# Output stage of an attention and feed-forward kernel: 1 MB |w| blocks, root first, and no block end before the feed-forward

### What does this kernel compute?

```
x = x + attention(layernorm(x)) @ w_o        # 16 heads, causal, latent q and kv
gamma_i = mean(|w_i|);  q(w) = clip(round(w / (gamma + 1e-8)), -1, 1)
x1 = layernorm(x) @ q(w1).T ;  x2 = layernorm(x) @ q(w2).T
x = x + (sigmoid(x1) * x2) @ q(w3).T         # w1, w2: 5632 x 2048, w3: 2048 x 5632
```

### What was edited?

The |w| chunks of the output stage become 43 whole blocks of 1 MB (128 x 2048), one in tile 0 and three in tiles 1 to 14, in three buffers of their own, loaded from GpSimd's queue. ScalarE takes the root of tile n-1 first in tile n, ahead of the blocks, and spreads the blocks around its other two steps. The blocks "e0" and "ffn" are gone: every engine's program runs on from the output stage into the feed-forward. The sums end in tile 14, and the thresholds, the first weight loads, the first signs and the first operand sums are placed among the steps of tile 15. Buffers of the feed-forward lie at other addresses, with waits of their own in its first windows.

```diff
-ABS_OUT = 6
+NBIG = 43
     for n in range(15):
-        out[n] = list(range(c, c + ABS_OUT))
-        c += ABS_OUT
+        k = 1 if n == 0 else 3
+        out[n] = list(range(c, c + 2 * k, 2))
+        c += 2 * k
...
+    bw = [sb("bw0", 2048, F32, at=gb_at)[0],
+          sb("bw1", 2048, F32, at=p_at + 8448)[0],
+          sb("bw2", 2048, F32, at=p_at + 16640)[0]]
...
             for n in range(NT):
                 t = TILES[n]
-                for c in out_c[ABS_OUT * n:ABS_OUT * n + ABS_OUT]:
-                    gload(c)
+                if n == NT - 2:
+                    ffn.first_loads(e, (0,))
+                elif n == NT - 1:
+                    ffn.first_loads(e, (1, 2))
...
+            for k, c in enumerate(BIG):          # gpsimd
+                if k == 0:
+                    e.wait_ge(s_ga, N_ATT)
+                elif k == 1:
+                    e.wait_ge(s_pv, 128)
+                    e.wait_ge(s_pt[1], 16 * 43)
+                    e.wait_ge(s_pt[2], 16 * 42)
+                elif k >= 3:
+                    e.wait_ge(s_bg, k - 2)
+                e.dma_start(bw[k % 3][:, :], big_src(c)
+                            ).then_inc(s_bw[k % 3], 16)
+            ffn.gpsimd(e)
...
-            ln_transpose(NT - 1)
+            ffn.tensor(e, lambda: ln_transpose(NT - 1))
...
-            for n in range(NT):                  # scalar
-                chunks = OUT_ABS.get(n, [])
-                if 1 <= n and n + 1 < NT:
+            for n in range(NT - 1):
+                chunks = OUT_ABS.get(n, [])
+                if n >= 1:
+                    outsqrt(n - 1)
+                for c in chunks[:1]:
+                    bigsum(c)
+                if n >= 1:
                     e.wait_ge(s_tt, 4 + 2 * n)
                     e.activation(ot[(n + 1) % 3][:, 1024:2048], ...
-                for c in chunks[:3]:
-                    absum(c)
+                for c in chunks[1:2]:
+                    bigsum(c)
                 if n >= 1:
                     ln_evac(n - 1)
-                for c in chunks[3:]:
-                    absum(c)
-                e.wait_ge(s_ob, n + 1)
-                ... Sqrt ...
-            ln_evac(NT - 1)
+                for c in chunks[2:]:
+                    bigsum(c)
+            outsqrt(NT - 2)
+            ffn.scalar(e, lambda: ln_evac(NT - 2), lambda: outsqrt(NT - 1),
+                       lambda: ln_evac(NT - 1))
...
-    with nc.Block("e0") as blk: ...
-    _emit_ffn(...)                               # with nc.Block("ffn")
...
+            add15(0)                             # vector, feed-forward
+            e.wait_ge(out["gm"], 1)
+            ... thresholds ...
+            add15(1)
+            evac14()
+            wadd_b(0)
+            e.wait_ge(out["xw"][0], 64)
+            sum1(0)
+            e.wait_ge(out["sp"], 112)
+            e.wait_ge(out["la"], 15)
             tsum(0, 0, T1v, B12, B11)
+            add15(2)
+            wadd_a(0)
+            e.wait_ge(out["lt"], 30)
+            sum2(0)
+            add15(3)
+            stats15()
+            tsum(0, 1, T2v, B22, T1v)
+            norm15()
+            sum3(0)
             tsum(0, 0, T3v, B22, B12)
-            tsum(0, 1, T2v, B22, T1v)
-            wadd_b(0)
-            sum1(0)
-            wadd_a(0)
-            sum2(0)
-            sum3(0)
+            evac15()
             tsum(0, 3, T4v, B21, T2v)
```

More of the change, by code:

```diff
@@ L36, in _chunk_schedule @@
     c = 0
-    lat, att, out = {}, {}, {}
+    att, out = {}, {}
     for s in range(NS):
@@ L42, in _chunk_schedule @@
     for n in range(15):
-        out[n] = list(range(c, c + ABS_OUT))
-        c += ABS_OUT
-    return lat, att, out, c
-LAT_ABS, ATT_ABS, OUT_ABS, N_EARLY = _chunk_schedule()
+        k = 1 if n == 0 else 3
+        out[n] = list(range(c, c + 2 * k, 2))
+        c += 2 * k
+    return att, out, c
+ATT_ABS, OUT_ABS, N_EARLY = _chunk_schedule()
+N_ATT = sum(len(v) for v in ATT_ABS.values())
+BIG = [c for n in range(15) for c in OUT_ABS[n]]
+assert len(BIG) == NBIG
 def _b_slot(h, i):
@@ L150, in build @@
     sin_sb, sin_at = sb("sin_sb", 2048, F32)
[L151 to L160, removed]
     epr, opr, eo_at = [], [], []
@@ L172, in build @@
     rt = [sb(f"rt{i}", 512, F32)[0] for i in range(2)]
+    qn, kn, qr, vv, hd_at = [], [], [], [], []
+    for i in range(2):
+        t, at = sb(f"qn{i}", 2048, BF16)
+        qn.append(t)
+        hd_at.append(at)
+        kn.append(sb(f"kn{i}", 2048, BF16)[0])
+        t, at = sb(f"qr{i}", 2048, BF16)
+        qr.append(t)
+        hd_at.append(at)
+        vv.append(sb(f"v{i}", NT * VW, BF16)[0])
     P0, p_at = sb("P0", PW, BF16)
-    P1, p1_at = sb("P1", PW, BF16)
-    P2, p2_at = sb("P2", PW, BF16)
-    P = [P0, P1, P2]
+    P = [P0, sb("P1", PW, BF16)[0], sb("P2", PW, BF16)[0]]
     PT = [sb(f"PT{i}", PW, BF16)[0] for i in range(3)]
@@ L201, in build @@
     ot = [sb(f"ot{i}", 2048, BF16, at=wh_at + 4096 * i)[0] for i in range(3)]
-    lo = [sb("lo0", 2048, F16, at=p2_at)[0], sb("lo1", 2048, F16, at=p_at)[0]]
-    idn16, _ = sb("idn16", 128, F16, at=p1_at)
+    lo = [sb(f"lo{i}", 2048, F16, at=p_at + 4096 * i)[0] for i in range(2)]
+    idn16, _ = sb("idn16", 128, F16, at=p_at + 8192)
+    bw = [sb("bw0", 2048, F32, at=gb_at)[0],
+          sb("bw1", 2048, F32, at=p_at + 8448)[0],
+          sb("bw2", 2048, F32, at=p_at + 16640)[0]]
     ps = nc.alloc_psum_tensor("ps", [128, 4096], F32)
@@ L238, in build @@
     s_ga = sem("ga")
+    s_bw = [sem(f"bw{i}") for i in range(3)]
+    s_bg = sem("big")
     s_sa, s_sd2 = sem("slot_act"), sem("slot_dve")
@@ L253, in build, with big_src @@
     s_lt, s_la, s_lv = sem("ln_pe"), sem("ln_act"), sem("ln_dve")
-    s_sp = sem("x_hat_out")
+    s_sp, s_sp8 = sem("x_hat_out"), sem("x_hat_out8")
+    s_gs, s_gm = sem("w_sum"), sem("w_total")
+    def big_src(c):
+        m, r, _ = CHUNKS[c]
+        return w_hbm[m].ap()[r * 128:(r + 1) * 128, :]
     def chunk_src(c):
@@ L259, in chunk_src @@
                              hf * 1024:(hf + 1) * 1024]
+    ffn = _ffn(nc, BB, bb_at, ffn_at, gb_at, hd_at, p_at, gpart, onesr, tcol,
+               stat, ps, w_hbm, xnew_hbm, xh_hbm, y_hbm, chunk_src,
+               dict(xw=s_xw, on=s_on, sp=s_sp, sp8=s_sp8, bg=s_bg, lt=s_lt,
+                    lv=s_lv, la=s_la, ad=s_ad, wp=s_wp, gm=s_gm))
     with nc.Block("main") as blk:
@@ L326, in _ @@
             xoload(3)
-            for c in OUT_ABS[0][0:2]:
-                gload(c)
-            out_c = [c for n in range(15) for c in OUT_ABS[n]][2:]
             def spill(n):
@@ L348, in _ @@
                     xoload(n + 3)
+            ffn.first_loads(e, (3,))
             spill(NT - 1)
-            for i in range(4):
-                e.wait_ge(s_xw[i], 64)
+            ffn.sync(e)
         @blk.gpsimd
@@ L702, in _ @@
                                            4 + hf).then_inc(s_tt, 1)
-                    if q == 2 and n >= 1:
+                    if q == 0 and n == NT - 1:
+                        e.wait_ge(s_gs, 1)
+                        e.matmul(ps[:, 4 * 512:4 * 512 + 2], onesr[:, :],
+                                 stat[:, 0:2], start=True, stop=True
+                                 ).then_inc(s_gm, 1)
+                    if q == (1 if n == NT - 1 else 2) and n >= 1:
                         ln_transpose(n - 1)
@@ L802, in ln_evac, with bigsum, outsqrt @@
                              ).then_inc(s_la, 1)
[L804 to L816 removed]
+            def bigsum(c):
+                k = BIG.index(c)
+                e.wait_ge(s_bw[k % 3], 16 * (k // 3 + 1))
+                e.activation(bw[k % 3][:, :], bw[k % 3][:, :], AF.Abs,
+                             accum_out=gpart[:, c:c + 1]).then_inc(s_bg, 1)
+            def outsqrt(n):
                 e.wait_ge(s_ob, n + 1)
@@ L1014, in _, with outadd @@
             ot_head(3)
-            def outadd(n):
+            def outadd(n, qs=range(4)):
                 e.wait_ge(s_xo[n % 4], 16 * (n // 4 + 1))
-                for q in range(4):
+                for q in qs:
                     c = slice(q * 512, (q + 1) * 512)
@@ L1029, in outadd, with outstats @@
                                       ).then_inc(s_tv, 1)
-                    if q == 2 and n >= 1:
+                    if q == 2 and 1 <= n < NT - 1:
                         ln_evac(n - 1)
-            def outnorm(n):
+            def outstats(n):
                 c = 60 + 2 * (n % 2)
@@ L1043, in outnorm @@
                           ).then_inc(s_ob, 1)
+            def outnorm(n):
+                c = 60 + 2 * (n % 2)
                 e.wait_ge(s_os, n + 1)
@@ L1059, in outnorm @@
                                 ).then_inc(s_on, 1)
-            for n in range(NT):
+            for n in range(NT - 1):
                 outadd(n)
@@ L1065, in _ @@
                     oevac(NS - 1)
-                outnorm(n)
[L1067 to L1091, removed]
+                outstats(n)
+                if n == NT - 2:
+                    e.wait_ge(s_bg, NBIG)
```

(176 more changed lines are left out.)

22 lines of the change are left out of this document (13 added, 9 removed).

### What does the profiler show before the change?

One profiled execution on the slowest core, in us unless ns is written; L12 is line 12 of the kernel. 1 busy time (PEld: TensorE's weight loads), 2 busy tenths in 40 slices (PEclk: granted clock), 3 DMA queues, 4 the chain that ended last, 5 costly groups with the idle time before them and its releaser, 6 DMA issues.

```text
span 3201.2 us, 47125 instructions; the slowest of 8 cores (3170.2 to 3201.2 us)
## 1 busy us (share of the span) xinstructions
PE 2786.1 (87%) x15812; PEld 1348.4 (42%) x15812; DVE 1802.2 (56%) x2638; ACT 1863.4 (58%) x1936; POOL 260.4 (8%) x308
## 2 busy tenths in 40 slices
PE   3878988988776766748998999999989999999999
PEld 2444545544343333323443434444434444444444
DVE  4646767777553223337777777422257777772221
ACT  1225666666551433337777777755557777776553
POOL 0013122222110000000000000111000000001110
PEclk9999999999887888879999999999999999999999
DMA  9427999999997777767776766776545545546662
GB/s 214 129 47 151 191 175 176 175 185 177 171 177 139 225 212 216 216 197 230 237 242 232 241 233 218 243 255 199 183 145 173 183 171 171 178 170 227 209 205 104
DMA packets 404202, 610.01 MB, mean 191 GB/s; under 512 B 314112, under 2 KB 314112, under 8 KB 363264
## 3 DMA queue, kind: packets, MB, share of 16 engines
q1 hardware_dynamic: 386816, 549.05, 60.4%
q0 software_dynamic: 17152, 57.95, 8.2%
HBM read 513.34 MB, written 37.75 MB: 172 GB/s over the span
## 4 chain that ended last, share of the span: by engine, by line
PE 46%; DVE 2%; DMA 2%; issue 2%; ACT 2%; DVEq 0%; SPq 0%; POOL 0%; ACTq 0%; POOLq 0%
PE ps L1778 28%; PE ps L1882 19%; DMA stg<-w_p 2%; ACT Bs L1374 1%; DVE gpart L1658 1%; DVE WA L1537 0%; DVE WB L1537 0%; ACT WB L1367 0%; DVE S L1580 0%; ACT u L1431 0%; DVE ps L1606 0%; DVE h_sb L1635 0%; DVE ps L1618 0%; ACT WA L1367 0%; DVE yo L1651 0%
## 5 line engine op out<-in xcount | busy, mean ns | idle before, releaser
L1374 ACT ACTIVATE Bs<-stg,tcol 128x2048 f16<-128x2048 f32 x264 | 525.5, 1991 | 9.4 <-DVE WA L1537 9.4
L1778 PE MATMUL ps<-T,S 128*128 128x512 f16 x2112 | 487.6, 381 | 1.8 <-DVE s L1598 0.8
L1367 ACT ACTIVATE WB<-stg,tcol 128x2048 f16<-128x2048 f32 x140 | 279.8, 1998 | 216.5 <-PE ps L1882 143.8
L1537 DVE TENSOR_TENSOR WB<-WB,Bs 128x2048 f16<-128x2048 f16 x140 | 171.5, 1225 | 389.0 <-ACT Bs L1374 389.0
L1882 PE MATMUL ps<-WB,h_sb 128*128 128x512 f16 x1664 | 365.0, 379 | 0.0
L1778 PE MATMUL ps<-BB,WA 128*128 128x512 f16 x1408 | 323.5, 383 | 41.7 <-DVE WA L1537 34.2
L715 ACT ACTIVATE gb<-gb 128x1024 f32<-128x1024 f32 x180 | 191.1, 1062 | 257.1 <-DMA gb<-w_p 257.0
L1778 PEld LDWEIGHTS ps<-T,S 128*128 128x128 f16 x2112 | 207.6, 98 | 255.5 <-issue 10.1
L1367 ACT ACTIVATE WA<-stg,tcol 128x2048 f16<-128x2048 f32 x124 | 247.6, 1997 | 102.6 <-PE ps L1882 84.3
L783 ACT ACTIVATE P<-ps,stat 128x1024 bf16<-128x1024 f32 x128 | 142.5, 1113 | 245.4 <-DVE stat L996 245.4
L1882 PE MATMUL ps<-WA,h_sb 128*128 128x512 f16 x1152 | 254.5, 379 | 0.0
(11 more groups left out here) (134 smaller groups left out, 3760.9 us busy)
## 6 DMA issues: line engine op xcount, KB each, us to landing
stg<-w_p SPq DMA_DIRECT2D x264, 1024.0 KB, 6.0
gb<-w_p SPq DMA_DIRECT2D x180, 512.0 KB, 4.7
ga<-w_p SPq DMA_DIRECT2D x84, 512.0 KB, 5.5
xs<-x SPq DMA_DIRECT2D x16, 1024.0 KB, 6.7
xo<-x SPq DMA_DIRECT2D x16, 1024.0 KB, 12.4
x_new<-xo SPq DMA_DIRECT2D x16, 1024.0 KB, 9.9
wo<-w_o POOLq DMA_DIRECT2D x16, 512.0 KB, 8.6
wh<-w_head POOLq DMA_DIRECT2D x16, 384.0 KB, 5.7
```

Of the source, the lines that this page charges most:

```text
L1367: e.activation(dst[:, :], stg[j % NSTG][:, :], AF.Sign, bias=tcol[:, 3 + m:4 + m])
L1374: e.activation(Bs[:, :], stg[j % NSTG][:, :], AF.Sign, bias=tcol[:, m:m + 1]).then_inc(s_sgn, 1)
L1537: e.tensor_tensor(w[:, :], w[:, :], Bs[:, :], op=OP.mult if _by_mask(j) else OP.add).then_inc(s_wq, 1)
L1778: ins = e.matmul(out.rearrange("p (a b) -> p a b", b=128), w[:, wc + kc * 128:wc + (kc + 1) * 128], mov[:, 0:4, mc + kc * 128:mc + (kc + 1 ...
```

### How long did it take before?

| | before |
|---|---|
| median of three runs | 3207.99 us |
| profiled execution: its own time, its span | 3202.72 us, 3201.2 us |
| spans of the eight cores | 3170.2 to 3201.2 us |
| PE busy over the span | 2786.1 us (87%) |
| DVE, ACT busy | 1802.2 us (56%), 1863.4 us (58%) |
| DMA, mean over the span | 191 GB/s |

### Faster or slower?

The edit saved 3.8% of the run time.

The changed kernel takes 3080.73 us (median of four runs, 3075.85 to 3106.19). With a fourth run of the kernel before its median is 3209.24 us, so the medians are 128 us apart. The ratio of the run means is 0.9617, with a 95% interval of 0.9583 to 0.9652, or 123 us. In some executions of the kernels of the experiments, the cores of one die or of both ran at a lower granted clock and took longer: medians in us are of all runs of a kernel, ratios leave those executions out. The prediction was 3106 us, range 3072 to 3150.

A forecast was written before the change was run, and what follows sets the result against it. The output stage was taken as bound by waits for |w| chunks, short of buffers, not by matmuls, with DMA left afterwards. 3208 - 83 (stage) - 19 (boundary) = 3106 us, range 3072 to 3150.

The forecast's parts named there:

- the stage was short of loads in flight, not of bandwidth: Output stage: |w| chunks come slowly for want of buffers, two of 512 KB, 4.8 us to land, at 209 GB/s.
- the root comes out from behind the chunks: Output stage, ScalarE's program: the root no longer stands behind the |w| chunks; VectorE waits 185.8 us for it.
- two halves of the chain of waits: Output stage: root behind chunks and 1 MB in flight both go; PE waits 107.8 us for the tile at the end.
- The size of the stage: Output stage: 19 to 19.5 us a tile instead of 24.6 us, 16 times some 5.2 us, about 83 us less.
- the DMA rate: Output stage: 5.1 MB a tile at an estimated 270 to 280 GB/s take about 18.5 to 19 us.
- The clock: Output stage: part of PE's clock returns from 0.85 granted; its work falls from 17.5 towards 16 us a tile.
- The boundary: Between output stage and feed-forward: gap of 29.1 us falls to 8 to 12 us, a gain of about 19 us.
- keep its time: Feed-forward: the feed-forward itself should take as long as before, so no term for it in the sum.
- The block ends: Behind the output stage: two block ends, named among the causes of the 29.1 us gap, with no size of their own.
- The strongest way to the other side: Output stage: late 1 MB blocks delay ScalarE's evacuations, PE at 26 us a tile, about 3220 us; slower given 0.03.

### Why was the prediction right, and where a step of it missed?

**The main cause.** The kernel became 3.8% faster because three 1 MB buffers of |w| loads took the place of two of 512 KB, and the output stage stopped waiting for data: 385.4 us became 270.6 us, where the sum over all stages fell by 121 us. With every other part of the change in place and only 1 MB in flight again, the stage took 381.0 us, so 110 of its 115 us hang on the three blocks; with two blocks of 1 MB it took 292.9 us. The other 4 us are about what the stage gains by summing 43 MB of |w| instead of 45: with 45 in the changed kernel it took 5.1 us more. Whether size or number of the loads did more in the step from two halves to two blocks is open.

**That the stage was short of loads in flight, not of bandwidth: right.** On core 4 DMA was busy 71% of the stage at 209 GB/s; with three blocks in flight it was busy 93% at 302 GB/s, moving the same 82 MB. The page "Perfetto Trace Analysis" of the Trainium skill, section Optimization Strategy, says that the same gap coming back on the engine that should be full can mean too little buffer space for the next tile. The trace agrees: TensorE's wait of up to 13.9 us for the normalised tile came back once a tile, 107.8 us in all, and with three buffers it is 7.5 us in all, the longest 1.3 us.

**That the root comes out from behind the chunks: wrong.** The root is ScalarE's square root for the normalisation. The prediction said that it would no longer stand behind the |w| sums in ScalarE's program, and counted two halves of the chain of waits that would go, this order and the depth in flight. ScalarE runs a loop, and the root at the head of tile n is where the root at the end of tile n-1 was; the trace shows 3 MB of |w| between two roots in both kernels. With the new order and only 1 MB in flight VectorE waited 154.4 us for roots and the stage gained 4 us; with three blocks in flight it still waits 77.6 us, where it was 185.8 us before. The order alone does not carry the gain; what it is worth beside three blocks no run shows.

**The size of the stage: right direction, too small.** 83 us were forecast (19 to 19.5 us a tile) and 115 us came (16.9 us). The term at fault is the DMA rate, put at an estimated 270 to 280 GB/s, for which the prediction gave no working; the stage moved 300 to 310 GB/s on the eight cores, and 5.1 MB a tile at 304 GB/s are the 16.9 us. From 1040 to 1240 us the cores moved 309 to 327 GB/s. The page "DMA: Bandwidth & Descriptors" of the Trainium skill, section Specifications, gives a limit of about 358 GB/s a core from HBM; the 327 GB/s lie below it. The clock returned as forecast: granted 0.99 instead of 0.85 on core 4, and TensorE's work a tile went from 17.5 to 15.7 us.

**The boundary: its gain was put too small, the give-back was missed.** Between the last w_o matmul and the first product of the feed-forward a gap of 8 to 12 us was forecast and one of 1.4 us came, 27 us less than before. But the feed-forward was said to keep its time, and its first pass (from its first product to its first w3 matmul) took 614.5 instead of 594.9 us. Without the overlap in the last token tile (the feed-forward's first loads, signs and operand sums among the steps of tile 15) the pass took 605.5 us: 9 us are the overlap's own price, because VectorE mixes the statistics of tile 15 with the first operand sums while PE waits. With two more blocks summed in the output stage, and the old schedule of |w| chunks in the feed-forward, the pass took 606.4 us: 8 us are the four chunks that the change moved into the feed-forward, with their denser schedule. With both undone it took 597.7 us; the 3 us that are left are no more than traces differ by. That the overlap shortens the whole kernel rests on the traces (stage, gap and first pass 13 us longer without it); the ratios, 0.9618 without and 0.9617 with it, do not show it. Gap and first pass together gained 8 us (10 us in a second trace) where 19 us were forecast.

**The block ends** were named as one part of the gap. With the work done one after the other but no block end, the gap was 26.7 us against 28.8 us, and in these 2.1 us lie also the sums and the matmul of the small block that stood between the block ends, and a table load of 1.28 us. What the block ends cost alone is not shown. What filled the gap was the serial chain of normalisation, load, signs and additions.

**The strongest way to the other side** was that blocks landing late on GpSimd's queue would hold TensorE through ScalarE's evacuations behind them, for about 3220 us; its own terms, 22 us more and 19 us less, come to 3211 us before the "few us of colder start". The landing did grow, to 14.4 us, but TensorE waited 4.0 us in the whole stage for such an evacuation (core 4).

The two misses, 32 us too little on the stage and about 10 us too much at the boundary, partly cancelled, so 3106 us missed 3080.73 us by less than the stage alone did. That much of the closeness was luck.

### What carries over to other kernels?

Where an engine waits for a stream of loads and DMA is well below full, count the bytes in flight and the turn of a buffer (landing plus use) before anything is reordered; bytes in flight over that turn is the rate, until the DMA engines fill up (a share of 0.99 here with three blocks, from 1040 to 1240 us on core 4). In an in-order loop, moving a step from the end of one turn to the head of the next moves nothing: write out two turns side by side first. When a gap between stages is overlapped, measure from the end of the first stage to a mark well inside the second, since a first product that starts early may only wait later.

### What did the runs show of the hardware that was not expected?

- All eight cores moved 300 to 310 GB/s over the output stage, and 309 to 327 GB/s between 1040 and 1240 us of their spans, at DMA shares of 0.93 to 0.99.
- Loads got slower one by one as more were in flight, 9.5 us to land a MB with two and 14.4 us with three, while the stage still shortened by 22 us. The loads of x rose with them, from 9.6 us with 1 MB of |w| in flight to 13.5 and 18.2 us (core 4).
- The mean granted clock of the stage, a mixture of stretches at 1.2 and at 2.4 GHz, followed the waits of PE: 0.87 with 1 MB in flight, 0.96 with two, 0.99 with three on core 4, and PE's busy time for the same work fell from 284 to 259 and 252 us.
